# Expert 3 split by GpSimd, experts 4 and 5 low parts by TensorE, and a new order of ScalarE's work before the first tile

## The diff under test

- GpSimd makes the lane numbers earlier, then the high part of expert 3 (ScalarE did), and two quarters of its low part instead of three; VectorE makes the other two, after the choice of group 1 instead of one ahead of `locate(0)`.
- ScalarE makes the high part of expert 4 where it made that of expert 3. The last five variances move ahead of the last copies of turned blocks. The high parts of experts 6 and 7 move from ahead of the shares to behind them.
- Seven of the eight low quarters of experts 4 and 5 are made by TensorE (`ident` times `wi`, plus `minus_eye` times `wi_hi`, in PSUM) and copied out by ScalarE; VectorE makes the eighth, and expert 6's low part earlier.
- Four dummy matmuls ahead of `count(1)` go, and 20 ahead of the first tile become 4.

```diff
@@ -64,6 +64,7 @@
 
         ident = sb("ident", [P, P])
         ident_h = sb("ident_h", [P, P], BF16)
+        minus_eye = sb("minus_eye", [P, P], F32R)
         batch_sel = sb("batch_sel", [B, B, P], BF16)
         below = sb("below", [P, P], BF16)
         ones = sb("ones", [P, P], BF16)
@@ -191,6 +192,9 @@
             return onehots_of(which, g)[:, i - GROUPS[g][0], :, c]
 
         ps_score, ps_mask = bank[0:2], bank[2:4]
+
+        PE_LOWS, PE_QUARTERS = (4, 5), 2 * DC - 1
+        ps_low = [bank[i] for i in (0, 1, 5, 7)]
         ps_cT, ps_q, ps_k = bank[4], bank[5], bank[4]
         ps_logit = [bank[5 if i // KT in (1, 3) and i < NT - 1 else 7][:, i * E:(i + 1) * E] for i in range(NT)]
         ps_xT = [bank[{NT - 7: 0, NT - 5: 1, NT - 3: 0, NT - 2: 1}.get(i, 6)] for i in range(NT)]
@@ -209,6 +213,9 @@
         s_wi = [sem(f"wi_loaded_{e}") for e in range(E)]
         s_wo = sem("wo_loaded")
         s_hi = [sem(f"wi_high_part_made_{e}") for e in range(E)]
+        s_less = sem("minus_eye_made")
+        s_lp = sem("low_parts_on_pe_made")
+        s_lpc = sem("low_parts_from_pe_copied")
         s_part = sem("gpsimd_quarters_made")
         s_split = sem("experts_split")
         s_zero = sem("zeros_made")
@@ -469,16 +476,14 @@
             pool.wait_ge(s_sc, 3 * KT + 1)
             low_quarter(pool, 2, 2)
             low_quarter(pool, 2, 3)
+            pool.wait_ge(s_kc, B)
+            pool.iota(lane_rep, [[1, P], [0, TOP_K]], base=0, channel_multiplier=0,
+                      allow_small_or_imprecise_dtypes=True).then_inc(s_rep, 1)
+            split_high(3)
             pool.wait_ge(s_x1, 2 * KT + 2)
             pool.wait_ge(s_sc, 3 * KT + 3)
             low_quarter(pool, 3, 0)
-            low_quarter(pool, 3, 1)
-            pool.wait_ge(s_x1, 3 * KT)
-            low_quarter(pool, 3, 2).then_inc(s_part, 1)
-            pool.wait_ge(s_kc, B)
-            pool.wait_ge(s_ms, KT)
-            pool.iota(lane_rep, [[1, P], [0, TOP_K]], base=0, channel_multiplier=0,
-                      allow_small_or_imprecise_dtypes=True).then_inc(s_rep, 1)
+            low_quarter(pool, 3, 1).then_inc(s_part, 1)
 
 
             pool.wait_ge(s_sq, NT)
@@ -610,6 +615,14 @@
                 if half == 1:
                     last.then_inc(s_hi[e], 1)
 
+            def low_out(q):
+                e, c = PE_LOWS[q // DC], q % DC
+                act.wait_ge(s_lp, q + 1)
+                if c == DC - 1:
+                    act.wait_ge(s_split, e)
+                ins = act.activation(wi_lo[:, e, c, :], ps_low[c][:, :], ACT.Copy)
+                ins.then_inc(s_split if c == DC - 1 else s_lpc, 1)
+
             def turned(i):
                 act.wait_ge(s_xT, i + 1)
                 if i >= 2:
@@ -619,6 +632,8 @@
             act.wait_ge(s_wT, 1)
             act.activation(wqkT[:, :, :].rearrange("p a o -> p (a o)"), bank[6][:, 0:2 * P], ACT.Copy).then_inc(s_wTc, 1)
             context_out(0)
+            act.wait_ge(s_const, 1)
+            act.activation(minus_eye[:, :], ident[:, :], ACT.Copy, scale=-1.0).then_inc(s_less, 1)
             act.wait_ge(s_kp, 16)
             act.activation(mask_b[:, :], kp8[:, :], ACT.Copy, scale=MASKED).then_inc(s_mb, 1)
             act.wait_ge(s_b, 32)
@@ -683,25 +698,21 @@
                     turned(KT * b + k - LAG)
                     variance(KT * b + k - LAG)
                     if k < 2:
-                        split_hi(b, k)
-            split_hi(C_AT, 0)
+                        split_hi(2 if b == 2 else C_AT, k)
             turned(NT - 5)
             turned(NT - 4)
             variance(NT - 5)
-            split_hi(C_AT, 1)
+            variance(NT - 4)
             turned(NT - 3)
-            variance(NT - 4)
             variance(NT - 3)
+            variance(NT - 2)
             turned(NT - 2)
-            variance(NT - 2)
+            variance(NT - 1)
             turned(NT - 1)
-            variance(NT - 1)
             split_hi(SCRAP_AT[0], 0)
             split_hi(SCRAP_AT[0], 1)
+            low_out(0)
             act.activation(table_trial[:, :], tgates[:, 0:1], ACT.Silu)
-            for e in PROB_AT:
-                split_hi(e, 0)
-                split_hi(e, 1)
             act.wait_ge(s_gap, 1)
             link(act.activation(tgap[:, :], gap[:, :], ACT.Tanh, scale=0.5))
             for c in range(TOP_K):
@@ -710,6 +721,14 @@
             link(last)
             act.wait_ge(s_norm, 1)
             act.dma_start(extra_v, extra[:, :, :]).then_inc(s_ext, 16)
+            low_out(1)
+            low_out(2)
+            split_hi(PROB_AT[0], 0)
+            split_hi(PROB_AT[0], 1)
+            split_hi(PROB_AT[1], 0)
+            split_hi(PROB_AT[1], 1)
+            low_out(3)
+            low_out(4)
 
             def rows_out(j):
 
@@ -754,6 +773,8 @@
             act.wait_ge(s_slot, 1)
             act.wait_ge(s_eid, 1)
             wo_high(0, expert(0))
+            for q in range(DC + 1, PE_QUARTERS):
+                low_out(q)
 
             def normalise(j):
 
@@ -889,6 +910,22 @@
                                          chose[:, i:i + 1, c, :].to_broadcast([P, NT - i, E]), start=False, stop=True,
                                          skip_group_check=True)
                 last.then_inc(s_rank, 1)
+
+            def low(q):
+
+                e, c = PE_LOWS[q // DC], q % DC
+                if q == 0:
+                    pe.wait_ge(s_less, 1)
+                    pe.wait_ge(s_xTc, NT)
+                if q == 2:
+                    pe.wait_ge(s_tp, B + 1)
+                if c == 0:
+                    pe.wait_ge(s_hi[e], 1)
+                if q >= DC:
+                    pe.wait_ge(s_lpc, c + 1)
+                pe.matmul(ps_low[c][:, :], ident[:, :], wi_sb[:, e, c, :], start=True, stop=False)
+                pe.matmul(ps_low[c][:, :], minus_eye[:, :], wi_hi[:, e, c, :], start=False, stop=True)\
+                  .then_inc(s_lp, 1)
 
             def place(g):
                 a, z = GROUPS[g]
@@ -951,15 +988,16 @@
                 if i == NT - 5:
                     count(0)
             route(NT - 1)
-            pe.wait_ge(s_t2, NT)
-            warm(bank[3], 4)
+            low(0)
             count(1)
             place(0)
+            low(1)
 
 
             pe.wait_ge(s_t2, NT)
             pe.wait_ge(s_tend, 1)
             pe.matmul(ps_tile, first_tile[0:1, :], ones[0:1, 0:1], start=True, stop=True).then_inc(s_tile, 1)
+            low(2)
             place(1)
             pe.wait_ge(s_slc, 1)
             pe.wait_ge(s_sel, 1)
@@ -1030,10 +1068,14 @@
                                      wo_sb[:, bass.ds(e, 1), c, :], start=(c == 0), stop=(c == MC - 1))
                 last.then_inc(s_y, 1)
 
+            for q in range(DC - 1, PE_QUARTERS):
+                low(q)
             pe.wait_ge(s_wo, 16 * E)
             pe.wait_ge(s_slot, 1)
-            warm(ps_y[0], 20)
+            warm(ps_y[0], 4)
             pe.wait_ge(s_eid, 1)
+            pe.wait_ge(s_lpc, PE_QUARTERS - 1)
+            pe.wait_ge(s_split, PE_LOWS[0] + 1)
             this = expert(0)
             rows_turn(0)
             for j in range(TILES):
@@ -1264,9 +1306,6 @@
             coefficients(B - 1)
             for k in range(KT):
                 residual(B - 1, k)
-
-            dve.wait_ge(s_part, 1)
-            low_quarter(dve, 3, 3)
             locate(0)
             top2(2 * KT, 3 * KT)
             dve.wait_ge(s_rep, 1)
@@ -1274,8 +1313,10 @@
             top2(3 * KT, NT - 1)
             top2(NT - 1, NT)
             choose(*GROUPS[1])
-            low_quarter(dve, 4, 0)
-            low_quarter(dve, 4, 1)
+
+            dve.wait_ge(s_part, 1)
+            low_quarter(dve, 3, 2)
+            low_quarter(dve, 3, 3)
 
 
             a, z = GROUPS[1]
@@ -1324,10 +1365,11 @@
                                      in1=landed_row[:, :, :].rearrange("p a b -> p (a b)")[:, 2:TILES + 1],
                                      op0=ALU.mult, op1=ALU.add).then_inc(s_need, 1)
 
-            low_quarter(dve, 4, 2)
-            low_quarter(dve, 4, 3)
-            split_low(dve, 5)
-            low_quarter(dve, 6, 0)
+            for c in range(DC - 1):
+                low_quarter(dve, 6, c)
+            dve.wait_ge(s_hi[PE_LOWS[1]], 1)
+            low_quarter(dve, PE_LOWS[1], DC - 1)
+            low_quarter(dve, 6, DC - 1)
 
             def prepare(j):
 
@@ -1375,13 +1417,10 @@
 
             dve.wait_ge(s_eid, 1)
             wo_low(0, expert(0))
-            for c in range(1, DC - 1):
-                low_quarter(dve, 6, c)
             for j in range(2):
                 prepare(j)
                 rows_lo(j)
                 if j == 0:
-                    low_quarter(dve, 6, DC - 1)
                     split_low(dve, E - 1)
             for j in range(TILES):
                 last = j == TILES - 1
```

## The computation

```python
def reference(x, ctx, mask_t, mask_bt, g_xattn, g_ffn, Wq, bq, Wk, bk, w_gate, wi_0, wi_1, wo):
    # x (4, 512, 512), ctx (4, 512, 128); 8 experts, top 2, hidden width 256; all float32
    q, k = ctx @ Wq.T + bq, ctx @ Wk.T + bk
    scores = (q @ k.T) * 128 ** -0.5 * layernorm(x)
    scores = where(mask, -inf, scores)
    x = x + tanh(g_xattn) * softmax(scores)
    xf = layernorm(x).reshape(2048, 512)
    top_logits, top_idx = top_k(xf @ w_gate, 2)
    weights = softmax(top_logits)
    # each token's two experts: silu(xf @ wi_0[e]) * (xf @ wi_1[e]) @ wo[e]
    return x + tanh(g_ffn) * (weighted sum of the two experts' rows)
```

## The kernel as it stood

| what | us |
|---|---|
| time, median of 3 | 296.54 |
| the profiled execution: its own time / its span | 298.64 / 296.5 |
| TensorE busy | 271.3 (91%) |
| VectorE busy | 204.4 (69%) |
| ScalarE busy | 180.6 (61%) |
| GpSimd busy | 149.6 (50%) |
| chain that ended last: TensorE / VectorE / GpSimd / ScalarE | 77% / 5% / 3% / 3% |
| one quarter of a low part on VectorE / on GpSimd | 0.69 / 1.39 |
| one quarter of a high part on GpSimd (expert 0) | 0.61 |
| granted TensorE clock, 70 to 80 / 80 to 88 / 88 to 92 / 92 to 96 us | 1.00 / 0.57 / 0.58 / 1.00 |
| TensorE busy in those stretches | 8.18 / 2.44 / 3.95 / 2.60 |

### One profiled run, no edit

One profiled execution on the slowest core, in us unless ns is written; L12 is line 12 of the kernel. 1 busy time (PEld: TensorE's weight loads), 2 busy tenths in 40 slices (PEclk: granted clock), 3 DMA queues, 4 the chain that ended last, 5 costly groups with the idle time before them and its releaser, 6 DMA issues.

```text
span 296.5 us, 5530 instructions
## 1 busy us (share of the span) xinstructions
PE 271.3 (91%) x1354; PEld 200.7 (68%) x1361; DVE 204.4 (69%) x528; ACT 180.6 (61%) x402; POOL 149.6 (50%) x178
## 2 busy tenths in 40 slices
PE   6799999999547899999999999999999999999960
PEld 2234366578423688888888888888888888888730
DVE  0667998999987857675757676766767575757510
ACT  2679999798933546565555556464646555555620
POOL 8233673651746324646455645555454646453342
PEclk9869999999958999999999999999999999999997
DMA  5999999939973506555738556645637554745400
GB/s 170 359 353 358 346 348 334 336 151 312 396 222 86 143 25 109 108 112 80 124 77 136 95 105 117 120 70 117 106 84 115 103 111 77 129 82 71 56 11 0
DMA packets 31821, 46.35 MB, mean 156 GB/s; under 512 B 5868, under 2 KB 16880, under 8 KB 31792
## 3 DMA queue, kind: packets, MB, share of 16 engines
q0 software_dynamic: 9008, 19.32, 35.7%
q1 hardware_dynamic: 19760, 26.54, 26.6%
q10 hardware_dynamic: 3024, 0.15, 0.5%
HBM read 28.62 MB, written 19.21 MB: 161 GB/s over the span
## 4 chain that ended last, share of the span: by engine, by line
PE 77%; DVE 5%; issue 5%; DMA 4%; POOL 3%; ACT 3%; POOLq 1%; SPq 1%; DVEq 0%; ACTq 0%
PE bank L993 36%; PE bank L1019 18%; PE bank L974 6%; PE bank L831 5%; DMA region<-in_mask_SxS_bk_dram 3%; PE bank L1003 3%; PE bank L841 2%; DVE wo_sb L1134 2%; POOL tmp L427 1%; PE bank L858 1%; PE bank L871 1%; DMA xg<-normed_rows,slot_row 1%; PE bank L818 1%; ACT before_hi L593 1%; PE bank L840 1%
## 5 line engine op out<-in xcount | busy, mean ns | idle before, releaser
L513 POOL DMA_INDIRECT out_dram<-y_sb,slot_row x39 | 63.6, 1632 | 83.7 <-ACT y_sb L751 56.6
L1373 DVE TENSOR_TENSOR wo_lo<-wo_sb,wo_hi 128x512 fp32r<-128x512 f32 x76 | 49.2, 689 | 44.7 <-ACT wo_hi L736 44.7
L736 ACT ACTIVATE wo_hi<-wo_sb 128x512 fp32r x76 | 43.8, 623 | 40.8 <-PE bank L1019 38.3
L505 POOL DMA_INDIRECT xg<-normed_rows,slot_row x39 | 40.1, 1028 | 18.6 <-issue 15.6
L993 PE MATMUL bank<-wi_hi,xgT_hi 128*128 x156 | 45.7, 414 | 0.9 <-ACT xgT_hi L719 0.9
L993 PE MATMUL bank<-wi_lo,xgT_hi 128*128 x156 | 42.9, 397 | 0.0
L993 PE MATMUL bank<-wi_hi,xgT_lo 128*128 x156 | 42.4, 393 | 0.0
L726 ACT ACTIVATE gate<-bank 128x256 f32<-128x256 f32 x39 | 15.1, 386 | 40.4 <-PE bank L993 40.4
L993 PEld LDWEIGHTS bank<-wi_hi,xgT_lo 128*128 128x128 f32 x156 | 29.3, 188 | 7.0
L993 PEld LDWEIGHTS bank<-wi_lo,xgT_hi 128*128 128x128 f32 x156 | 29.3, 189 | 6.8
L993 PEld LDWEIGHTS bank<-wi_hi,xgT_hi 128*128 128x128 f32 x156 | 26.4, 189 | 4.7 <-issue 1.3
(11 more groups left out here) (164 smaller groups left out, 459.2 us busy)
## 6 DMA issues: line engine op xcount, KB each, us to landing
wi_sb<-in_L_ffn_wi_dram SPq DMA_DIRECT2D x16, 512.0 KB, 9.6
normed_rows<-wo_sb SPq DMA_DIRECT2D x4, 1024.0 KB, 7.3
out_dram<-wo_sb SPq DMA_DIRECT2D x4, 1024.0 KB, 9.4
wo_sb<-in_L_ffn_wo_dram SPq DMA_DIRECT2D x8, 512.0 KB, 8.6
wo_sb<-in_x_dram SPq DMA_DIRECT2D x3, 1024.0 KB, 10.0
before_hi<-in_ctx_dram SPq DMA_DIRECT2D x4, 256.0 KB, 9.3
wo_sb<-in_x_dram SPq DMA_DIRECT2D x2, 512.0 KB, 6.6
xg<-normed_rows,slot_row POOLq DMA_INDIRECT x39, 4.2
```

Source lines behind the costliest of these rows:

```text
L505: pool.indirect_dma_start(xg[:, q, :], None, rows, bass.IndirectOffsetOnAxis(ap=slot_row[:, j:j + 1], axis=0)).then_inc(s_g[q], 16)
L513: pool.indirect_dma_start(out, bass.IndirectOffsetOnAxis(ap=slot_row[:, j:j + 1], axis=0), y_sb[:, j % 2, :], None, bounds_check=tokens - ...
L736: act.activation(wo_hi[:, c, :], wo_sb[:, bass.ds(e, 1), c, :].rearrange("p a d -> p (a d)"), ACT.Copy).then_inc(s_woh, 1)
L1373: dve.tensor_tensor(wo_lo[:, c, :], wo_sb[:, bass.ds(e, 1), c, :].rearrange("p a d -> p (a d)"), wo_hi[:, c, :], ALU.subtract).then_inc(s_ ...
```

## Timing with the edit

New time over old: 1.0255, so slower.

The changed kernel took 304.11 us (median of 4 runs, 301.1 to 305.21), the kernel before 296.15 us: a ratio of 1.0255, 95% interval 1.0173 to 1.0338. So it is slower, by 1.7 to 3.4%. The profiled execution took 303.25 us with a span of 301.4 us (before: 298.64 and 296.5).

A forecast was written before the change was run, and what follows sets the result against it. TensorE works without a gap from about 101 us, so only the first tile's start counts; terms sum to -1 to +2 us, most likely +0.4, giving 296.9 us, range 293.5 to 298.6 us.

The forecast's parts named there:

- the stretch of routing: Ahead of the first tile: given no term of its own; VectorE and GpSimd only move up together by 0.7 us.
- the extra work of GpSimd beside VectorE's residuals: GpSimd quarter taken out beside VectorE's residuals: may give up to 1 us, which four copies on GpSimd can take back.
- the two half splits that go from ahead of the last variance: Chain before the first tile: last variance comes about 1.3 us earlier, little of that expected to arrive.
- GpSimd's inverse root would meet VectorE's onehots of group 1 again: Before the extras: both engines move up 0.7 us, so the small multiply, 3.85 us, meets the onehots again.
- Its strongest way to the other side: Inverse root ends before group 1's onehots: no 3.85 us stall, extras by 85, gather about 86.5, time 293.8 us.
- ScalarE's copies and splits behind the extras: After the extras: 8.7 us of ScalarE work, not the gather, sets the first normalisation, between 93.7 and 94.7.
- The first tile might run slowly for want of dummies: TensorE's dummies up to the first tile shrink from 5.89 us to 4: a slow first tile costs 0 to 1.5 us.
- VectorE's one quarter less beside the first tile: Beside the first tile: VectorE has one quarter less to make, -0.4 us.

## Afterwards

### Why the prediction was wrong

The main cause of the slowdown, from 296.15 to 304.11 us: the change lets GpSimd subtract expert 3's low part just as VectorE makes a residual for which TensorE waits. The residual takes 1.83 us instead of 0.75, TensorE stands idle for 1.23 us instead of 0.16, and its granted clock then stands at 0.50 of full (1.2 instead of 2.4 GHz) from 63 to about 87 us. The transposes and router products there, 13.15 us long before, take 20.94 us, of which the next stage gives 2.9 back. In the kernel before the same two engines collide as well, but on the next residual, for which TensorE is not waiting. With GpSimd's subtraction held back until that residual the kernel took 298.67 us; with the collision left in and six more dummy matmuls in TensorE's gap it took 298.68 us; the kernel before with this part of the change alone (GpSimd makes expert 3's high part and so subtracts earlier) took 302.67 us against 296.38, its four runs from 300.18 to 307.23; and the kernel before with nothing but three dummies taken out of that wait took 299.38 us, with 0.86 us of idle time and the clock at 0.50 behind it. Why the clock stayed down for 24 us in the changed kernel, and for only 7 in the profiles of these last two, is open.

What remained, some 2 us, is a second idle stretch. The change keeps 4 of 20 dummies ahead of the first tile. With the subtraction held back, so that routing runs at full clock, this leaves TensorE idle for 5.23 us; the first tile then ran at a clock of 0.50 and took 9.37 us instead of 6.34. With both mended (the subtraction held back, and 26 dummies ahead of the first tile) the kernel took 296.97 us against 296.99 before, ratio 0.998 (0.9934 to 1.0026): the rest of the change gains nothing that can be measured.

The steps of the prediction, one by one:

- It took the stretch of routing as fixed, and moved VectorE and GpSimd up by the 0.7 us of one quarter. This is the step that failed. It did count the extra work of GpSimd beside VectorE's residuals, as up to 1 us given and taken back, but as time of VectorE alone. It did not ask which residual would be hit, whether TensorE had work in the meantime, and what its clock would do after an idle microsecond. That term was put at 0 and was +7.8 us in the profiled executions, and 5.4 us of the kernel's time between the medians.
- One of its readings was off: the two half splits that go from ahead of the last variance are 2.2 us of ScalarE (four quarters took 2.19), not 1.3. With routing at full clock the onehots of group 1 began 1.2 us earlier than in the kernel before with 4 dummies (76.76 against 77.96 us; both executions had the full clock at their start), not 0.7. It did not matter, as the first tile's transposes came at 92.50 and 92.59 us.
- GpSimd's inverse root would meet VectorE's onehots of group 1 again and stall for 3.85 us. In the changed kernel it did not (0.22 us), as routing came so late. With routing back at full clock it did, at exactly 3.85 us, so the reasoning held for the case that it described. Its strongest way to the other side had the stall gone, the gather behind the slot rows at 86.5 us, and 293.8 us: the stall went and the gather did wait for the slot rows, but these were late as well, so that it started at 92.22 us, and the time rose.
- ScalarE's copies and splits behind the extras (the shares of the two experts), not the gather, would set the first normalisation. So it was: in the changed kernel and with the subtraction held back ScalarE went from its last copy straight into that normalisation (at 97.03 and 91.37 us), where before it stood idle for 4.14 us until the gather landed. The store of the extras, which this step counts from, was issued at 86.24 us before, not at 85.9.
- The first tile might run slowly for want of dummies, 0 to 1.5 us. The mechanism was right. In the profile of the changed kernel it was 1.33 us, within that range, where TensorE's products for the low parts had kept it busy until 96 us. Where routing ran at full clock it was 3.0 us, outside it, and 2.3 us in the medians when the 16 dummies alone were taken from the kernel before.
- VectorE's one quarter less beside the first tile, -0.4 us: with the clock at 1.00 the first tile took 6.08 us instead of 6.34, one profile of each. That this was the quarter's doing is not shown: the wait for VectorE in it was 0.62 us instead of 0.90, but it was 0.62 as well in the kernel before with 4 dummies, where VectorE's work is as before.

The Trainium skill bears on both halves. SBUF — State Buffer, section "Who interferes with whom", states that a VectorE instruction with two SBUF inputs contends with a GpSimd instruction that reads SBUF, and that whichever is issued first keeps the shared pair. The traces agree: the residual reads `prob` and `x`, and took 1.83 us beside GpSimd's two subtractions and 0.75 us with them held back. And where a residual had begun just ahead of a subtraction (60.73 against 60.89 us, subtraction held back), it was the subtraction that took longer, 1.71 us instead of 1.28. TensorE: Matmul & The Clock Gate, section "What's actually happening", calls throttled the default state and says that activity releases it. The traces agree only in part: the clock fell after the idle stretches of 1.23 and 0.86 us and came back ahead of the first tile under 20 dummies, but it stayed at 0.50 from 63 to 80 us with TensorE busy 16.77 of 17 us, and with the subtraction held back and 26 dummies it fell as well, between 66 and 70 us, out of work nearly as dense.

### What to carry to other kernels

When work moves to another engine, ask which instruction on the critical path will stand beside it, and look at the gap that this opens on TensorE rather than at the delay on the engine that was hit: 1.2 us of idle time cost 5.4 us here, as the work behind the gap was TensorE's own and ran at half clock. It need not: 1.24 us of idle time some 20 us later, in the kernel with the subtraction held back, was not followed by a fall. Dummy matmuls in a short wait are part of the schedule; size them to the wait again after every change, and read the granted clock by stretches before the sum of busy times. A term for the clock belongs in a prediction wherever TensorE is already near the end of a wait that dummies fill.

### What the runs showed of the hardware

- Idle stretches of 0.86, 1.22 and 1.23 us ahead of one residual (three kernels) were each followed, within about 2 us, by a granted clock of 0.50; with 0.16 us at the same place it stayed at 1.00 through routing in the kernel before and with GpSimd's subtraction held back. Removing three dummies of about 0.2 us each cost 3.0 us in the median (299.38 against 296.38).
- An idle stretch alone does not decide it. Stretches of 1.24 us at 79 us (subtraction held back) and at 83 us (the same with 26 dummies) were followed by no fall within 9 us, and in the latter the clock was 0.61 in 66 to 70 us with TensorE busy 5.66 of the 6 us before.
- The clock came back at different times: after about 7 us in the kernel before with GpSimd's part of the change alone, and in the kernel before without three dummies; after 24 us in the changed kernel, with TensorE busy 16.77 of 17 us from 63 to 80. Why it took so long there was not found.
- The clock can differ between executions at their start (0.53 in 14 to 20 us in the kernel before, 1.00 in the same kernel with 4 dummies before the first tile, which is alike up to there), and one block of routing then started at 62.66 instead of 60.47 us. The times vary by as much: 39 of 42 executions of the kernel before lay between 295.4 and 299.8 us. That the start is what divides them is not shown. Small effects need medians here, and one profile of each kernel is not a comparison.
- A GpSimd multiply of 16 columns took 3.85 us instead of 0.22 beside VectorE's six 16-bit onehot operations, in the kernel before and with the subtraction held back. In the five other kernels in which GpSimd was at work as these began, one small operation took 3.84 to 3.89 us in the same way; in the changed kernel it was done before them, and none did.
